# A new order of work in the first attention of a decoder layer: a unit's values a step later, its projection a pair later, more banks at the start

### Which function is being tuned?

```python
x = layernorm(x + attn(x, Wqkv, Wproj, bproj))            # 16 heads of 16, band mask of +-8 tokens
x = layernorm(x + xattn(x, ctx, w_qkv, w_proj, b_proj))   # 256 own keys and 77 context keys, no mask
x = layernorm(x + ffn(x, router, gate, up, down))         # 8 experts, top 2, silu(x Wg) * (x Wu), then Wd

def attn(x):
    q, k, v = split_heads(x @ Wqkv)
    p = softmax(where(mask, q @ k.T * SCALE, -1e9))
    return (p @ v) @ Wproj + bproj
```

### What was edited?

In TensorE's list of a step, the last unit's weighting moves into the next step, behind its first pair of scores; the projection of s - 1 moves from behind pair 0 to behind pair 1, the second half of the features from behind pair 1 to behind pair 2, and the turn of x, with what follows it, from behind pair 4 to behind pair 5. The turned maxima follow pair 6, not pair 5. The lists of ScalarE and VectorE are changed to match. At the start, five fillings get five banks, the weights are loaded and split in thirds, SyncE issues all of the early loads, ScalarE issues half of the moves of sequence 0 and the move of its turned maxima, and the maxima move in one DMA where there were three (in the second attention too).

```diff
+        early = {(0, 0): a_bank, (0, 1): m0, (0, 2): m1, (1, 0): st_bank[0], (1, 1): st_bank[1]}
+        def own_bank(st, b):
+            return early.get((st.low, b), a_bank) if st.low == st.high else a_bank
+        def load_maxima(eng, st):
+            eng.wait_ge(nm_drained, st.s + 1)
+            eng.dma_start(qs[ROWS:ROWS + 3, st.par], nmT[:, st.par]).then_inc(nm_loaded[st.par], 16)
 ...
-            for s in range(2):
-                load_x(batch(s))
+            load_x(batch(0))
+            sp.dma_start(by_k(w_raw[0])[:, :, C:], wqkv[:, :, C:]).then_inc(w_loaded[1], 16)
+            load_x(batch(1))
+            sp.dma_start(const[:], hbm["const"]).then_inc(kept_loaded, 16)
 ...
+            for half in range(HALVES):
+                move_part(sp, batch(0), half, 0)
             load_x(batch(2))
             sp.wait_ge(ks_set, 1)
-            for s in range(2):
-                for half in range(HALVES):
-                    move(batch(s), half)
-                if s == 0:
-                    load_x(batch(3))
-            load_maxima(batch(0))
+            for half in range(HALVES):
+                move(batch(1), half)
+            load_x(batch(3))
 ...
# TensorE, one step
-                for pair in range(H // 2):
-                    if pair == 6 and st.before(B - 1):
-                        turn_maxima(nxt)
-                    then(scores, st, 2 * pair)
-                    then(scores, st, 2 * pair + 1)
-                    if pair == 0:
-                        for t in range(TT):
-                            for a in range(PAIRS):
-                                tail(project, st, t, a)
-                        ahead(own_features, st, 2, 0)
-                    if pair == 1:
-                        ahead(own_features, st, 2, 1)
-                    if pair == 2:
-                        weigh_between(st, 0)
-                    if pair == 3:
-                        ahead(own_values, st, 1)
-                    if pair == 4:
-                        then(tail, turn_x, st)
-                        weigh_between(st, 1)
-                        then(tail, project_q, st)
-                    if pair == 5:
-                        tail(project_k, st)
-                    if pair == 6:
-                        for c in range(TT):
-                            weigh(st, 2, c)
-                tail(project_v, st)
-                for c in range(TT):
-                    weigh(st, 3, c)
+                pair_of_scores(0, (1, 1))
+                tail(weigh_unit, st, UNITS - 1)
+                ahead(own_features, st, 2, 0)
+                pair_of_scores(1, (1, 2))
+                for t in range(TT):
+                    for a in range(PAIRS):
+                        tail(project, st, t, a)
+                pair_of_scores(2, (1, 2))
+                ahead(own_features, st, 2, 1)
+                pair_of_scores(3, (1, 2))
+                weigh_unit(st, 0)
+                pair_of_scores(4, (1, 2))
+                pair_of_scores(5, (1, 1))
+                tail(turn_x, st)
+                weigh_unit(st, 1)
+                ahead(own_values, st, 1)
+                tail(project_q, st)
+                pair_of_scores(6, (0, 0))
+                if st.before(B - 1):
+                    turn_maxima(nxt)
+                tail(project_k, st)
+                weigh_unit(st, 2)
+                pair_of_scores(7, (0, 0))
                 tail(project_v, st)
-                for c in range(TT):
-                    weigh(st, 3, c)
 ...
# ScalarE, the start
+            act.wait_ge(ks_set, 1)
+            for half in range(HALVES):
+                move_part(act, batch(0), half, 1)
+            drain_maxima(batch(0))
+            load_maxima(act, batch(0))
 ...
# VectorE, one step (number of the next sequence's maxima done before a piece)
+                due = [(2, tail, turn_out, st, 3), (2, tail, invert, st, 3), (2, tail, divide, st, 3),
+                       (2, tail, turn_back, st, 3), (4, ahead, own_rest, st, 2, 0),
+                       (5, tail, add_up, st), (5, tail, statistics, st), (6, tail, collect, st),
+                       (9, ahead, own_rest, st, 2, 1), (10, tail, refine, st, 0), (11, turn_out, st, 0),
+                       (11, tail, refine, st, 1), (11, invert, st, 0), (12, tail, refine, st, 2),
+                       (12, tail, refine, st, 3), (13, tail, refine, st, 4), (13, divide, st, 0),
+                       (16, tail, low_x, st), (16, turn_out, st, 1), (16, invert, st, 1), (16, divide, st, 1),
 ...
```

More of the change, by code:

```diff
@@ L209, in first_attention @@
         m0, m1 = bank("m0"), bank("m1")
-        w_loaded = [sem(f"w_loaded{i}") for i in range(2)]
+        w_loaded = [sem(f"w_loaded{i}") for i in range(3)]
         w_high, w_split, kept_loaded, kept_ready = sem("w_high"), sem("w_split"), sem("kept_loaded"), sem("kept_ready")
@@ L256, in by_k, with third, move_part @@
             return a.rearrange("p (k n) -> p k n", k=KT)
+        def third(a, b):
+            return by_k(a)[:, :, b * C:(b + 1) * C]
+        early = {(0, 0): a_bank, (0, 1): m0, (0, 2): m1, (1, 0): st_bank[0], (1, 1): st_bank[1]}
+        def own_bank(st, b):
+            return early.get((st.low, b), a_bank) if st.low == st.high else a_bank
+        def move_part(eng, st, half, i):
+            hs = slice(half * H // HALVES, (half + 1) * H // HALVES)
+            eng.wait_ge(own_ready, st.s * 2 + (i + 1))
+            row = 0
+            for lo, hi in PLANES["qk"[i]]:
+                for l in range(lo, hi):
+                    eng.dma_start((qs, ks)[i][row:row + D, st.par, hs, 0:N], own[:, st.par, i, l, half * N:(half + 1) * N]
+                                  ).then_inc(qk_loaded[st.par][half], 16)
+                    row += D
+        def load_maxima(eng, st):
+            eng.wait_ge(nm_drained, st.s + 1)
+            eng.dma_start(qs[ROWS:ROWS + 3, st.par], nmT[:, st.par]).then_inc(nm_loaded[st.par], 16)
         @block.sync
         def _(sp):
-            sp.dma_start(by_k(w_raw[0]), hbm["wqkv"].rearrange("(k p) n -> p k n", p=P)).then_inc(w_loaded[0], 16)
+            wqkv = hbm["wqkv"].rearrange("(k p) n -> p k n", p=P)
+            sp.dma_start(third(w_raw[0], 0), wqkv[:, :, 0:C]).then_inc(w_loaded[0], 16)
             def load_x(st):
@@ L286, in move @@
             def move(st, half):
[L288 to L303, removed]
+                for i in range(2):
+                    move_part(sp, st, half, i)
             def store_x(st):
@@ L319, in store_projected @@
                              ).then_inc(p_stored, 16)
-            for s in range(2):
-                load_x(batch(s))
+            load_x(batch(0))
+            sp.dma_start(by_k(w_raw[0])[:, :, C:], wqkv[:, :, C:]).then_inc(w_loaded[1], 16)
+            load_x(batch(1))
+            sp.dma_start(const[:], hbm["const"]).then_inc(kept_loaded, 16)
+            sp.dma_start(by_k(w_raw[1]), hbm["wx"].rearrange("(k p) n -> p k n", p=P)).then_inc(w_loaded[2], 16)
             for s in range(2):
@@ L325, in _ @@
                 load_c(batch(s))
+            for name in ("wp1", "wp2"):
+                sp.dma_start(kept[name][:], hbm[name]).then_inc(kept_loaded, 16)
+            for name in ("bp1", "bp2"):
+                for t in range(TT):
+                    sp.dma_start(kept[name][:, t], hbm[name].to_broadcast([P, C])).then_inc(kept_loaded, 16)
+            sp.dma_start(kept["rw"][:], hbm["rw"].rearrange("(k p) e -> p k e", p=P)).then_inc(kept_loaded, 16)
+            for t in range(TT):
+                sp.dma_start(kept["rb"][:, t], hbm["rb"].to_broadcast([P, NE])).then_inc(kept_loaded, 16)
+            for half in range(HALVES):
+                move_part(sp, batch(0), half, 0)
             load_x(batch(2))
             sp.wait_ge(ks_set, 1)
-            for s in range(2):
-                for half in range(HALVES):
-                    move(batch(s), half)
-                if s == 0:
-                    load_x(batch(3))
-            load_maxima(batch(0))
+            for half in range(HALVES):
+                move(batch(1), half)
+            load_x(batch(3))
             def step(st):
@@ L348, in step @@
                         tail(store_x, st)
-                        ahead(load_maxima, st, 1)
+                        ahead(lambda nxt: load_maxima(sp, nxt), st, 1)
                 tail(store_projected, st)
@@ L400, in own_features @@
                 if b == 0:
-                    if st.high < 1:
-                        pe.wait_ge(w_split, 1)
                     pe.wait_ge(x_split, st.s + 1)
-                    if st.low == st.high == 1:
-                        pe.wait_ge(v_drained, 1)
-                    if st.since(2):
+                if st.high < 1:
+                    pe.wait_ge(w_split, b + 1)
+                if st.since(2):
+                    if b == 0:
                         pe.wait_ge(nm_drained, st.s - 1)
-                else:
-                    pe.wait_ge(own_res_ready, st.s * 2 + 1)
```

(111 more changed lines are left out.)

### Where does the old version spend its time?

How to read it: one execution, slowest core, us unless ns; L and a number is a source line. 1 busy time by engine, 2 the same in 40 slices (tenths; PEclk the granted TensorE clock), 3 DMA queues, 4 the chain that set the end, 5 groups by cost and what they waited for, 6 DMA issues and landing times. The chain is left out here.

```text
span 1654.3 us, 39967 instructions
## 1 busy us (share of the span) xinstructions
PE 1447.1 (87%) x12956; PEld 1213.5 (73%) x12956; DVE 1086.5 (66%) x2511; ACT 830.5 (50%) x1599; POOL 929.5 (56%) x1170
## 2 busy tenths in 40 slices
PE   4599999999769898898896599999999999999990
PEld 3477777777635455555554499999999999999990
DVE  3376676766557688787874567576675666756754
ACT  2244444444415455565564356555565555655545
POOL 4234434444210233233233598989989989889980
PEclk8799999999959899999998799999999999999995
DMA  6255665665923645444541567667566575665545
GB/s 167 64 132 136 144 156 125 156 139 129 208 55 88 181 133 137 121 134 114 132 124 53 187 203 234 211 202 238 182 230 214 195 240 188 219 225 178 191 115 210
DMA packets 190409, 268.30 MB, mean 162 GB/s; under 512 B 36016, under 2 KB 164224, under 8 KB 175360
## 3 DMA queue, kind: packets, MB, share of 16 engines
q1 hardware_dynamic: 174192, 246.23, 50.0%
q0 software_dynamic: 14304, 18.75, 5.5%
q10 hardware_dynamic: 1840, 2.41, 0.6%
HBM read 188.70 MB, written 52.65 MB: 146 GB/s over the span
## 5 line engine op out<-in xcount | busy, mean ns | idle before, releaser
L1399 DVE TENSOR_REDUCE c_nm<-c_sm 128x1 f32<-128x333 f32 x512 | 237.0, 487 | 53.2 <-PE c_sm L1143 51.8
L1927 POOL TENSOR_TENSOR e_wd<-wd_raw,e_wd 128x512 fp32r<-128x512 f32 x156 | 243.6, 1562 | 12.7
L1872 DVE TENSOR_TENSOR e_h<-e_u,e_silu 128x512 f32<-128x512 f32 x156 | 106.3, 682 | 204.0 <-PE e_u L1782 203.8
L1852 DVE TENSOR_TENSOR gu_lo<-gu_raw,gu_hi 128x1024 fp32r<-128x1024 f32 x156 | 194.7, 1249 | 33.6 <-ACT gu_hi L1810 33.6
L1329 ACT ACTIVATE c_pm<-c_st 128x512 f32<-128x512 f32 x256 | 138.7, 593 | 128.5 <-PE c_st L1156 128.3
L1810 ACT CAST gu_hi<-gu_raw 128x1024 fp32r<-128x1024 f32 x156 | 163.3, 1048 | 77.3 <-PE e_u L1782 50.5
L1143 PE MATMUL c_sm<-ks,qs 96*128 96x333 bf16 x512 | 162.4, 329 | 27.2 <-DMA ks<-scratch_k 11.5
L1913 POOL DMA_INDIRECT scratch_sum<-e_y,e_home x78 | 156.9, 2011 | 41.2 <-issue 25.7
L1780 PE MATMUL e_g<-e_x_hi,gu_hi 128*128 128x256 f32 x624 | 175.3, 281 | 4.4 <-DVE e_h L1872 3.0
L1795 PE MATMUL e_y<-e_wd,e_h_hi 128*128 128x256 f32 x624 | 178.9, 287 | 0.0
L1797 PE MATMUL e_y<-e_wd,e_h_lo 128*128 128x256 f32 x624 | 176.4, 283 | 0.0
(11 more groups left out here) (208 smaller groups left out, 4087.3 us busy)
## 6 DMA issues: line engine op xcount, KB each, us to landing
gu_raw<-in_wg SPq DMA_DIRECT2D x39, 1024.0 KB, 6.8
gu_raw<-in_wu SPq DMA_DIRECT2D x39, 1024.0 KB, 9.4
wd_raw<-in_wd SPq DMA_DIRECT2D x39, 1024.0 KB, 4.7
qs<-b_own SPq DMA_DIRECT2D x192, 64.0 KB, 2.5
ks<-b_own SPq DMA_DIRECT2D x192, 64.0 KB, 2.8
e_xs<-scratch_xs SPq DMA_DIRECT2D x39, 260.0 KB, 8.2
ks<-scratch_k SPq DMA_DIRECT2D x32, 249.8 KB, 4.4
scratch_q<-b_planes SPq DMA_DIRECT2D x16, 384.0 KB, 2.9
```

The source lines that it names most:

```text
L1399: nc.vector.reduce_max(nm[:, st.par, n // TT, n % TT:n % TT + 1], sm_bank[n % sms][:, 0:NK], AX.X, negate=True).then_inc(sm_drained, 1)
L1852: nc.vector.tensor_tensor(gu_lo[:, :, :, cut], gu_raw[:, st.par, :, :, cut], gu_hi[:, :, :, cut], ALU.subtract).then_inc(gu_split, 1)
L1927: nc.gpsimd.tensor_tensor(wd[:, st.par, cut, 1], wd_raw[:, cut], wd[:, st.par, cut, 0], ALU.subtract).then_inc(wd_split, 1)
```

### What were the times without the change?

| what | value |
|---|---|
| median of 3 runs | 1655.88 us (1654.93 to 1657.29) |
| profiled execution: its own time, its span | 1656.08 us, 1654.3 us |
| mean granted clock of TensorE | 0.949 of full speed |
| busy: TensorE, VectorE, ScalarE, GpSimd | 1447.1, 1086.5, 830.5, 929.5 us |
| TensorE busy in 0 to 30, 30 to 60, 60 to 80 us | 9.67, 14.22, 15.95 us |
| TensorE busy in 200 to 240, 320 to 360 us | 36.27, 37.51 us |
| granted clock in 30 to 60, in 200 to 400 us | 0.50, 1.00 |

### What was predicted before the run?

The prediction took TensorE to bound the first attention's steps (25.40 us each). 12 us net from the steps and 12 us from the start gave 24 us, 1632 us, range 1617 to 1644; faster by over 0.2% had chance 0.91.

### Did it help?

About level: a run takes 0.46% less time than it did.

| what | before | changed |
|---|---|---|
| median of 20 runs | 1655.03 us (1642.17 to 1661.58) | 1644.71 us (1635.95 to 1654.81) |
| ratio of the two | | 0.9954, 95% interval 0.9937 to 0.9972 |
| profiled execution: its own time, its span | 1656.08, 1654.3 us | 1653.32, 1651.5 us |
| mean granted clock of that execution | 0.949 | 0.945 |

The change makes the kernel faster by about half a per cent: 7.6 us by the ratio (4.6 to 10.4 by its interval), 10.3 us by the medians, where 24 us were forecast and 1644 us was the upper end of the range. The profiled execution of the changed kernel lies above the median of its 20 runs, so its stages are compared here by their parts and not by its span.

The account below looks back on a forecast made before the run.

Parts of the forecast that it names:

- 12 us from the start: Kernel start: TensorE's late first work, bank wait 5.3 us and maxima wait 11.7 us shrink; 8 plus 4, 12 us.
- 12 us from the steps of the first attention: First attention: `a_bank` wait and most of the split's wait go, about 5 us given back; 12 us net.
- the wait for `a_bank`: TensorE, second half of the features: 1.13 us a step, 14.7 us over 13 steps, all taken away.
- the split of the turned x: TensorE's 3.3 us wait; values placed between the turn of x and its first use take most of it.
- The chain to the turn of x: Projection, addition, statistics, norm, turn of x: a wait of up to 0.5 us a step gives back about 5 us.
- the strongest danger: Chain longer than thought, holding TensorE 2.2 us in each of 15 steps: 33 us lost, 1662 us; slower 0.05.
- the estimated 7: Time between projection's end and turn of x after the change: some 7 us, about what the chain needs.
- 8 us counted from the wait for the turned maxima: Start: the maxima's own queue takes most of TensorE's 11.7 us wait for them, say 8.
- 4 us net: Start: thirds and five banks could take 10 more, but constants hold the first maxima, so 4 counted.
- the constants: Start: still loaded with everything else, they then hold the first maxima, cutting a possible 10 us to 4.
- the norm's wait at nothing or at 1 us: First attention's steps: the range's ends take TensorE's wait for the norm as nothing or 1 us a step.
- a start of 18 or 6 us: Kernel start: the range's ends take its gain as 18 or 6 us, where 12 us were counted.

### Why was the prediction wrong?

The prediction counted 12 us from the start and 12 us from the steps of the first attention, and nothing elsewhere. The measured gain is 7.6 us by the ratio to the kernel before, 10.3 us by the medians. It is the sum of three terms, of which one came out with the other sign and one was missing.

**The main cause.** The new order of a step loses time: with the three engines' old lists and all else of the change, the kernel took 1630.93 us (0.9852 of the time before); with the new lists it took 1644.71 us (0.9954). That is a loss of about 17 us by the ratios, 14 by the medians, where 12 us of gain were forecast. TensorE's new list puts pair 2 of the scores, with three row maxima of the next sequence, straight behind the projection. VectorE reduces those maxima, but in its own list the addition (0.69 us) and the statistics (0.75 us) of that projection come first, and TensorE has but two banks for maxima, so it stands 1.13 us in a step. A second wait of 0.90 us follows in pair 4, where VectorE has refinings of the norm and the turning out of a unit between its reductions. With one piece put elsewhere, the second half of the features (1.6 us of TensorE's work) straight behind the projection and ahead of pair 2, the first wait alone went: a step fell from 25.8 to 24.75 us and the kernel to 1633.54 us (0.9868). That gives back 14 of the 17 us.

**The step that failed** is the 12 us counted from the steps. The prediction said that the wait for `a_bank`, 14.7 us over 13 steps, would be taken away, since a projection and two pairs of scores now lie between the halves of the features. It was: no such wait is left in the steps. But it took a wait's end for a gain and put the waits that those pieces themselves may bring at nothing. The two pairs carry six maxima that VectorE must reduce, and in 75 to 420 us TensorE now waits 28.4 us for VectorE's reductions, in place of the 14.7 us and of 3.3 us for the split of the turned x. In one step the idle time was 1.13 + 0.3 us before, with some 0.4 us inside the projection's 2.36 us, which takes 1.94 us afterwards; it is 1.13 + 0.90 + 0.16 us after.

**The chain to the turn of x**, from the projection through addition, statistics and norm, was named as the strongest danger: up to 0.5 us a step in the sum, 2.2 us in the worst case. TensorE waits 0.16 us for it. That is little only because the waits for maxima come first: between the end of the projection (101.57 us) and the turn of x (111.57) lie 10.0 us, not the estimated 7, some 2.2 of them idle, and the normed x is ready at 111.52. So the 0.90 us are not the maxima's alone: without that wait, and with the norm no sooner, TensorE would have waited for the norm. (Before the change the projection ends at 232.24 + 2.36 = 234.60 us, not at the 234.24 that the prediction took; this changes no term.)

**The half clock.** In 88 to 410 us the granted clock was 1.00 in the kernel before and in all kernels without the first wait, and 0.97 and 0.99 in the two with it: the changed kernel, and the same with three moves put back in the second attention. Five steps in the middle of the changed kernel's trace hold a stretch of 3.4 us at half clock each and last 27.3 us, not 25.8. But that execution took 1653.32 us against a median of 1644.71; in the trace with the three moves back, whose first attention is the same, these middle steps have no such stretch and last 25.86 us. With the old lists they last 25.25 us, so the new order costs about 0.6 us a step at full clock, by estimate 9 us over 15 steps. How much of the rest of the 17 us is half clock, and how much is scatter between runs, is not shown.

**The start** was right in size: 12 us were forecast, and step 1 begins at 67.74 us where it began at 79.52, and at 66.81 us with the old lists. That the sum came out is in part luck, as its parts did not: of 8 us counted from the wait for the turned maxima 4.0 came (11.7 to 7.7 us), while of the rest, where 4 us net were counted, the first matmul comes 7.1 us earlier and the waits for a bank (5.3 us) went, and the keys' moves hold the first maxima for 14.1 us where the forecast named the constants.

**The missing term** is the second attention. The diff makes one move of three there too, and the prediction counted nothing for it. With three moves put back there alone the kernel took 1659.01 us, 1.002 of the time before, so the one move gives about 11 us. SyncE issues the three in 1.8 to 1.9 us and the one in 0.78 us, ahead of the loads of queries and keys in the same queue; TensorE's waits for key loads fell from 11.5 to 2.3 us and for the turned maxima from 15.4 to 11.6 us, while those for VectorE's maxima grew from 6.1 to 11.6. That is 7.5 us net of the 15.5 by which the part is shorter in the traces; the rest goes with the half clock, whose time in that part fell from 56.5 and 65.0 us in the two kernels with three moves to between 36.5 and 43.4 in the four with one. The Trainium skill, in "DMA: Bandwidth & Descriptors", section "Anatomy of one DMA — SWDGE (gpsimd) path", gives a DMA a fixed part of about 2.0 us that does not hang on its size, for moves that GpSimd issues. The trace of the kernel before has a median of 1.8 us from issue to landing for these 8 KB moves, which SyncE issues, near that figure.

So the sum in place of the forecast is: start about 13 us and the one move about 11 us, together 0.9852 of the time before, 24 us by that ratio; the new order takes back about 17 us by the ratios, and some 7 us are left. The share of the start is that sum less the one move's; the start was not run alone, but step 1 of the kernel with the old lists begins 12.7 us earlier than before. That the kernel became faster at all was luck by the forecast's account: with the three moves back in the second attention, so with the two terms that it did count, it was no faster (1.002).

The range, 1617 to 1644 us, does not come out of its own terms either: some 17 us from the steps, less 15 steps of the norm's wait at nothing or at 1 us, and a start of 18 or 6 us give about 1621 to 1648.

### What carries over to other kernels?

When a piece of work moves on the busiest engine, list what the other engine does in its own list at the place where the piece now lands, and how many buffers lie between the two: a filler that needs the second engine itself (here maxima that VectorE must reduce) hides nothing while that engine is at something longer than the buffers hold. Behind the piece that sets the second engine to work, put work that needs nothing of it at once; here the second half of the features in that place gave back 14 of the 17 us. And look for every place that a shared helper or a like edit touches; the move that was merged in passing in the second attention was worth about 11 us, nearly as much as the start.

### What was not expected of the hardware?

- In the changed kernel two short waits a step (2.2 us with the norm's) went with stretches of 3.4 us at half clock, 1.2 of 2.4 GHz: the granted clock was 0.97 in 88 to 410 us. With the first wait gone, 1.1 us of waits a step, it was 1.00, and so it was in the kernel before, with 1.4 us of waits and some 0.4 us within the projection. The waits alone do not decide it: with the same 2.2 us a step, the execution with three moves in the second attention had 0.99, and no half clock in its middle steps. The Trainium skill, in "TensorE: Matmul & The Clock Gate", section "Part 1: The HAM clock gate (the "warmup" mystery)", says that the throttled clock is the default and that activity lifts it; the rows agree in direction.
- Taking an instruction out from between two small dependent ones on VectorE (two numbers a partition each) did not bring the second one's end forward: the second refining took 0.60 us with the turning out of a unit ahead of it and 0.96 us without, and ended 1.24 us after the first in both. Why is not shown.
